# Cross attention: row maxima two groups ahead of their use, and POOL's division and addition of a batch in halves

## The chip, the cores and the metric

The kernel runs on one core of one Trainium2 chip. The metric is device time in microseconds (us) for one launch. A profile of one execution comes with it; times in it are counted from the start of its span.

## The reference

The program is two decoder layers on x of 8 batches, 256 tokens, 512 features: a gated linear recurrence, a cross attention, a mixture of experts, a self attention, a channel attention against a context and a second mixture of experts, each added to x. Only the cross attention matters here:

```python
def _L0_xattn_ref(target, source, target_mask, source_mask, Wq, bq, Wk, bk, Wv, bv):
    q = jnp.einsum('oc,bct->bot', Wq, target) + bq[None, :, None]
    k = jnp.einsum('oc,bcs->bos', Wk, source) + bk[None, :, None]
    v = jnp.einsum('oc,bcs->bos', Wv, source) + bv[None, :, None]
    # 16 heads of 16 channels, t and s of 512
    dot = jnp.einsum('bhdt,bhds->bhts', q, k) / math.sqrt(HEAD_DIM)
    mask = target_mask[:, :, :, None] * source_mask[:, :, None, :]
    dot = mask * dot - (1.0 - mask) * NEG
    amap = jax.nn.softmax(dot, axis=-1) * mask
    out = jnp.einsum('bhts,bhds->bhdt', amap, v)
...
x = x + _L0_xattn_ref(_layernorm(x), ctx_2048, mask, mask, ...)
```

## The kernel before

A stage ahead of this one projects queries, keys and values and writes them to DRAM: queries and keys each in three bf16 parts, whose products together keep the precision of float32. `cross_attend` (from L711) is the stage that the diff touches. It works in groups of four heads: 4 groups make a batch, 8 batches make 32 groups (`N_GROUPS`). Each group has slots in SBUF for its query stack `q`, key stack `k` and values `v`, eight slots in a ring.

A group is computed twice. First `scores_for_max` (L880) makes its 16 tiles of scores with query rows on the partitions, and VectorE reduces each to the negative row maximum (L967). There are three PSUM banks for these tiles, so TensorE may be three tiles ahead of VectorE. The 16 maxima of each row are transposed by TensorE (`max_transpose`, L874), read by ScalarE (`read_max`, L1014), split by POOL into three bf16 parts (`split`, L1045) and sent by three DMAs on POOL's queue into three more rows of the group's query stack (`place_max`, L1059, the DMAs L1066). Later `scores` (L906) makes the scores a second time, transposed and with those rows, so that the maximum is already subtracted; ScalarE takes the exponential (L1026), and `values` (L896) multiplies with the values and with columns of ones, which yields the softmax's sums.

TensorE interleaves the two: in the turn of group n it does the scores and values of n and the scores for the maxima of group n + `AHEAD`. Ahead of the turn it waits until the maxima of n have landed (L923). The transposition in that turn, ahead of its second quarter, is that of the group before the one whose maxima are being made, so POOL's `place_max` in turn n serves group n + `AHEAD` - 1. Before the first turn, the maxima of `AHEAD` groups are made alone; in the last `AHEAD` turns there are none to make.

The softmax's division and the residual are done once a batch, one batch late. In a batch's first turn ScalarE reads out the last group of the batch before into `total` (L1012). SyncE then sends the sums to a compact tile `den` (`spread_sums`, L813), VectorE takes the reciprocal between the maxima of two groups (`inverse`, L972, after the first group's), SyncE writes the inverses to DRAM (L819) and spreads them into `inv` (`spread_inverses`, L824), POOL multiplies (`divide`, L1072, after the second group's `place_max`) and adds to x (`add_residual`, L1078, after the third group's). SyncE stores that x (`store_x`, L806), waits for the store, and loads the x of the next batch but one into the same tile (`load_x`, L801).

SyncE's order is written out by hand in one queue, for each batch: load of a group, `spread_sums`, load, `spread_inverses`, load, load, `store_x`, `load_x`. A load is nine DMAs (L792 to L797), six groups ahead. Its first four batches after the first are a loop of two turns; the rest is unrolled. The last batch's division and addition are VectorE's (L994, L997).

Of the kernel before, what the change touches and what calls it, by code (L numbers as in the profile page):

```python
# [18 lines left out]
ALU = mybir.AluOpType  # L19
# [690 lines left out]

def cross_attend(nc, x_in, mask_den, q_parts, k_parts, q_mask, k_mask, v_aug, inverses, ident_dram, x_out):  # L711

    AHEAD = 3
    SLOTS = 2 * GROUPS
    LOADED = 6
    TILES = GROUP * S_TILES
# [5 lines left out]
    with Stage(nc, "xatt") as st:  # L722
# [60 lines left out]
        with nc.Block() as block:  # L783
            @block.sync
            def _(sp):
# [15 lines left out]
                        sp.dma_start(x[s][ROW_TILE * h:ROW_TILE * h + HD], x_view[b, h]).then_inc(x_loaded[s], 16)  # L801

                def store_x(b, s):
                    sp.wait_ge(x_done, 2 + b + 1)
                    for h in range(GROUP):
                        sp.dma_start(out_view[b, h], x[s][ROW_TILE * h:ROW_TILE * h + HD]).then_inc(x_stored[s], 16)  # L806

# [8 lines left out]
                def spread_inverses(b):  # L816

                    sp.wait_ge(inv_done, b + 1)
                    sp.dma_start(inverses[b].rearrange("h (j c) -> (h j) c", j=ROW_TILE), den[:]).then_inc(inv_stored, 16)  # L819
                    sp.wait_ge(inv_stored, 16 * (b + 1))  # L820
                    sp.wait_ge(ratio_done, 1 + b)
                    sp.sem_inc(sp_seen, 1)
                    for h in range(GROUP):
                        sp.dma_start(inv[ROW_TILE * h:ROW_TILE * h + HD].rearrange("p g t -> p (g t)"),  # L824
                                     inverses[b, h:h + 1].to_broadcast([HD, GROUPS * D])).then_inc(inv_loaded, 16)
# [174 lines left out]
            @block.scalar  # L1000
            def _(act):
                rows = P // (GROUP * GROUPS)
                for n in range(GROUP * GROUPS):
                    act.dma_start(m_den[n * rows:(n + 1) * rows], mask_den).then_inc(m_den_loaded, 16)
                act.sem_inc(exp_done, 2)
                act.sem_inc(out_read, 1)

                def read_out(b, s, g):
                    act.wait_ge(out_full, 2 + S_TILES * (GROUPS * b + g + 1))
                    if g == 0:  # L1010
                        act.wait_ge(x_done, b + 1)
                    nc.scalar.activation(total[s][:, g], out_ps[:], ACT.Copy).then_inc(out_read, 1)  # L1012

                def read_max(m, g):  # L1014

                    act.wait_ge(mT_full, 2 + m + 1)
                    act.wait_ge(mT_split, m)
                    nc.scalar.activation(m_full[:], s1_ps[0:TILES, s1_bank(g, MAX_AT), 0:P], ACT.Copy).then_inc(mT_read, 1)

                def batch(b, s, first):  # L1020
                    for g in range(GROUPS):
                        n = GROUPS * b + g
                        for u in range(UNITS):
                            act.wait_ge(out_full, S_TILES * n + u // 2 + 1)
                            act.wait_ge(s2_full, UNITS * n + u + 1)
                            nc.scalar.activation(probs[:, u % 4], s2_ps[:, u % 2], ACT.Exp).then_inc(exp_done, 1)  # L1026
                            if u == 2 and (not isinstance(b, int) or n + AHEAD <= N_GROUPS):
                                read_max(n + AHEAD - 1, (g + AHEAD) % GROUPS)
                            if u == 1:
                                if g > 0:  # L1030
                                    read_out(b, s, g - 1)
                                elif not first:
                                    read_out(b - 1, 1 - s, GROUPS - 1)

                for m in range(AHEAD - 1):
                    read_max(m, m + 1)
                by_batch(act, batch, 3)
                read_out(B - 1, 1, GROUPS - 1)

            @block.gpsimd  # L1040
            def _(pool):
                pool.sem_inc(x_done, 2)
                pool.sem_inc(ratio_done, 1)

                def split(n, g):  # L1045
# [20 lines left out]
                        pool.dma_start(q[slot][MAX_ROW + j:MAX_ROW + j + 1].rearrange("j h (t p) -> j (h t) p", p=P),  # L1066
                                       m_part[part % 2][:, j]).then_inc(m_loaded, 16)

                def divide(b, s):
                    pool.wait_ge(inv_loaded, 16 * GROUP * (b + 1))  # L1070
                    pool.sem_inc(ratio_seen, 1)
                    nc.gpsimd.tensor_tensor(total[s][:], total[s][:], inv[:], ALU.mult).then_inc(ratio_done, 1)  # L1072

                def add_residual(b, s):
                    pool.wait_ge(ratio_done, b + 2)
                    pool.wait_ge(x_loaded[s], 8 * GROUP * (b - s + 2))
                    pool.sem_inc(ratio_seen, 1)
                    nc.gpsimd.tensor_tensor(x[s][:], x[s][:], total[s][:], ALU.add).then_inc(x_done, 1)  # L1078

                def batch(b, s, first):  # L1080
                    for g in range(GROUPS):
                        m = GROUPS * b + g + AHEAD - 1
                        if not isinstance(b, int) or m < N_GROUPS:
                            place_max(m, g + AHEAD - 1, (GROUPS * s + g + AHEAD - 1) % SLOTS)
                        if not first and g == 1:
                            divide(b - 1, 1 - s)
                        if not first and g == 2:
                            add_residual(b - 1, 1 - s)

                for s in range(SLOTS):  # L1090
                    nc.gpsimd.memset(k[s][96:P], 1.0).then_inc(consts, 1)
# [1292 lines left out]
```

## Time and profile before

| | |
|---|---|
| median of 3 runs | 2037.8 us (2036.83 to 2038.59) |
| the profiled execution | 2034.35 us, its span 2032.7 us |
| busy over the span | TensorE 87%, VectorE 48%, ScalarE 32%, POOL 25% |
| cross attention | some 300 to 737 us of the span |

TensorE's busy time counts pipelined matmuls whose ends are modelled. POOL's and SyncE's DMA issues are not counted as busy. "Idle before" an instruction is the idle time of its engine, put down to what ended it.

### The profile page before, as it was taken

How to read it: one execution, taken by the hardware profiler on the slowest of the kernel's cores; microseconds unless marked ns; L12 is line 12 of the kernel's file. 1: busy time of each engine (PE TensorE's matmuls, PEld its weight loads, DVE VectorE, ACT ScalarE, POOL GpSimd, SP SyncE). 2: the span in 40 equal slices, each digit the busy share in tenths (PEclk: the TensorE clock that was granted, in tenths of full speed). 3: DMA queues.
4: the chain of work that ended last, by engine and by line, in shares of the span. 5: the costliest groups of instructions: out<-in, count | busy, mean ns of one | idle time of the engine just before them, and what ended most of it. 6: DMA issues, size and time to landing. Idle time of an engine off the chain costs nothing. (4 is left out here: it accounts for less than half of the span.)

```text
span 2032.7 us, 37977 instructions
## 1 busy us (share of the span) xinstructions
PE 1774.1 (87%) x13228; PEld 1106.6 (54%) x13228; DVE 974.9 (48%) x1877; ACT 650.8 (32%) x1181; POOL 501.3 (25%) x622
## 2 busy tenths in 40 slices
PE   6994857999999915999949999987979999999987
PEld 5882421222222214788847677653434448888876
DVE  4566967888888444122224455545654211111111
ACT  3561431777777811422211111101211102222211
POOL 1001334244444311322221212200010112333342
PEclk9996985999999956999979999988989999999999
DMA  3014879587885266344321111104242027485662
GB/s 127 13 40 171 265 244 172 111 129 125 140 136 83 44 191 235 131 149 155 99 84 33 41 36 46 36 12 161 93 138 106 21 73 213 109 241 148 151 134 37
DMA packets 137205, 237.35 MB, mean 117 GB/s; under 512 B 24240, under 2 KB 70248, under 8 KB 136480
## 3 DMA queue, kind: packets, MB, share of 16 engines
q1 hardware_dynamic: 93520, 149.30, 28.9%
q0 software_dynamic: 24208, 61.59, 12.2%
q10 hardware_dynamic: 19392, 25.43, 3.5%
q8 instruction: 41, 0.67, 0.1%
q14 instruction: 44, 0.36, 0.1%
HBM read 166.04 MB, written 69.57 MB: 116 GB/s over the span
## 5 line engine op out<-in xcount | busy, mean ns | idle before, releaser
L1928 PEld LDWEIGHTS moe_gu_ps<-moe_xsT,moe_wgu 128*128 128x128 f32 (+1 forms) x3104 | 359.0, 188 | 44.4 <-issue 43.3
L1928 PE MATMUL moe_gu_ps<-moe_xsT,moe_wgu 128*128 128x128 f32 (+1 forms) x3104 | 362.1, 276 | 5.1 <-issue 4.5
L967 DVE TENSOR_REDUCE xatt_neg_max<-xatt_s_ps 128x1 f32<-128x512 f32 x512 | 318.6, 684 | 70.9 <-PE xatt_s_ps L893 70.6
L1026 ACT ACTIVATE xatt_probs<-xatt_s_ps 128x1024 f32<-128x1024 f32 x256 | 251.0, 1020 | 93.8 <-PE xatt_s_ps L910 93.7
L893 PE MATMUL xatt_s_ps<-xatt_k,xatt_q 102*128 102x512 bf16 x512 | 186.3, 406 | 33.9 <-DMA xatt_v<-v_aug 29.9
L2171 DVE TENSOR_TENSOR moe_act_t<-moe_gate,moe_gu_ps 128x128 f32<-128x128 f32 (+1 forms) x194 | 55.5, 287 | 275.8 <-ACT moe_gate L2002 275.8
L1936 PE MATMUL moe_y_ps<-moe_wd,moe_act_t 128*128 128x512 f32 (+1 forms) x388 | 181.4, 598 | 6.1 <-DVE moe_act_t L2171 6.1
L2002 ACT ACTIVATE moe_gate<-moe_gu_ps 128x128 f32<-128x128 f32 (+1 forms) x194 | 53.7, 277 | 388.9 <-PE moe_gu_ps L1928 388.8
L910 PE MATMUL xatt_s_ps<-xatt_q,xatt_k 105*128 105x512 bf16 x512 | 152.8, 381 | 0.8 <-ACT xatt_probs L1026 0.2
L893 PEld LDWEIGHTS xatt_s_ps<-xatt_k,xatt_q 102*128 102x128 bf16 x512 | 40.8, 98 | 196.4 <-DVE xatt_neg_max L967 115.5
L2176 DVE TENSOR_SCALAR moe_y<-moe_y_ps,moe_slot_weight 128x512 f32 x77 | 57.8, 751 | 186.7 <-PE moe_y_ps L1936 164.1
L902 PE MATMUL xatt_out_ps<-xatt_probs,xatt_v 128*32 128x512 f32 x1024 | 136.4, 604 | 0.7 <-ACT xatt_probs L1026 0.7
L2220 POOL DMA_INDIRECT moe_ring<-moe_xn,moe_slot_token x92 | 89.6, 974 | 105.7 <-DVE moe_slot_row L2186 33.3
L1936 PEld LDWEIGHTS moe_y_ps<-moe_wd,moe_act_t 128*128 128x128 f32 (+1 forms) x388 | 68.4, 192 | 63.5 <-issue 38.9
L2236 POOL DMA_INDIRECT out<-moe_y,moe_slot_row x32 | 50.7, 1585 | 176.6 <-DVE moe_y L2176 95.5
L1878 PE MATMUL moe_gu_ps<-moe_ring,moe_wgu 128*128 128x512 f32 (+1 forms) x192 | 86.1, 609 | 1.2 <-ACTq L1976 1.2
L910 PEld LDWEIGHTS xatt_s_ps<-xatt_q,xatt_k 105*128 105x128 bf16 x512 | 48.5, 98 | 64.1 <-ACT xatt_probs L1026 13.6
L1836 PE MATMUL moe_y_ps<-moe_ident,moe_ring 128*128 128x128 f32 x128 | 24.3, 352 | 53.6 <-DMA moe_rw<-in_moe_router 39.7
L1510 PE MATMUL cattn_s_ps<-cattn_xn,cattn_src 128*128 128x512 f32 x128 | 57.9, 607 | 13.0 <-DMA cattn_src<-in_ctx 13.0
L1991 ACT ACTIVATE moe_xs<-moe_ring 128x512 f32 (+1 forms) x81 | 50.3, 621 | 45.1 <-POOLq L2225 33.9
L1214 PE MATMUL sattn_q_ps<-sattn_xT,attn_wq 128*128 128x128 f32 x512 | 63.7, 285 | 0.9 <-ACT sattn_xT L1287 0.9
L293 PE MATMUL lru_gates_ps<-lru_xT,lru_wi 128*128 (+1 forms) x256 | 62.1, 386 | 1.7 <-ACTq L318 1.7
(252 smaller groups left out, 2464.2 us busy)
## 6 DMA issues: line engine op xcount, KB each, us to landing
moe_wd<-in_moe_w_down SPq DMA_DIRECT2D x24, 512.0 KB, 7.4
moe_wgu<-in_moe_w_gate SPq DMA_DIRECT2D x16, 704.0 KB, 5.0
moe_wgu<-in_moe_w_up SPq DMA_DIRECT2D x16, 704.0 KB, 7.5
y_rows<-moe_y POOLq DMA_DIRECT2D x37, 256.0 KB, 2.3
v_aug<-xproj_v_out POOLq DMA_DIRECT2D x8, 1024.0 KB, 5.9
xatt_v<-v_aug SPq DMA_DIRECT2D x32, 256.0 KB
moe_xn<-moe_ring ACTq DMA_DIRECT2D x8, 1024.0 KB, 9.9
k_parts<-xproj_part ACTq DMA_DIRECT2D x16, 384.0 KB, 6.7
```

The source lines that it names most:

```text
L293: mm = nc.tensor.matmul(gates_ps[:, e, g], w[:, c, e * P:(e + 1) * P], xT[:, c, bass.ds(i * STEP, STEP)], start=(c == 0), stop=(c == DC - 1))
L893: nc.tensor.matmul(s1_ps[:, s1_bank(g, job)], q[slot][0:MAX_ROW, h, t * P:(t + 1) * P], k[slot][0:MAX_ROW, h, :], start=True, stop=True).t ...
L902: mm = nc.tensor.matmul(out_ps[at, :], v[slot][:, t, at], probs[:, 2 * (t % 2) + h // 2, h % 2], start=(t == 0), stop=(t == S_TILES - 1), ...
L910: mm = nc.tensor.matmul(s2_ps[:, pair, r], k[slot][0:DEPTH, h, t * P:(t + 1) * P], q[slot][:, h, :], start=True, stop=True)
L967: nc.vector.tensor_reduce(neg_max[g % 2][:, j:j + 1], s1_ps[:, bank], AX.X, ALU.max, negate=True).then_inc(max_done, 1)
L1026: nc.scalar.activation(probs[:, u % 4], s2_ps[:, u % 2], ACT.Exp).then_inc(exp_done, 1)
L1214: mm = nc.tensor.matmul(out[:, m * P:(m + 1) * P], w[:, c, m * P:(m + 1) * P], xT[s][:, c], start=(c == 0), stop=(c == DC - 1))
L1510: mm = nc.tensor.matmul(s_ps[:, e], src[s][:, c, e * P:(e + 1) * P], xn[s][:, c], start=(c == 0), stop=(c == CC - 1))
L1878: mm = nc.tensor.matmul(gu_ps[0:size, 2 * (m % 2) + g], sgu[:, g, c, at:at + size], xT[:, c, b * BLK:(b + 1) * BLK], start=(c == 0), stop= ...
L1928: mm = nc.tensor.matmul(gu_ps[0:size, m, g * P:(g + 1) * P], wgu[s][:, g, c, at:at + size], xsT[:, c], start=(c == 0), stop=(c == DC - 1))
L1936: mm = nc.tensor.matmul(y_ps[:, 0], act_t[0:size, m], wd[s][0:size, m], start=(m == 0), stop=(m == FT - 1))
L2220: pool.indirect_dma_start(ring[:, at:at + D], None, xn_rows[:, :], bass.IndirectOffsetOnAxis(ap=slot_token[:, n:n + 1], axis=0)).then_inc( ...
```

## The change

`AHEAD` becomes 2, so the maxima of a group are made two turns ahead of its scores. POOL's division and addition each work on halves of the batch's four groups: the two divisions follow `place_max` of the second and the third group, both additions follow `place_max` of the fourth. The semaphores count halves.

```diff
-    AHEAD = 3
+    AHEAD = 2
...
                 def store_x(b, s):
-                    sp.wait_ge(x_done, 2 + b + 1)
+                    sp.wait_ge(x_done, 4 + 2 * b + (2 if not isinstance(b, int) or b + 1 < B else 1))
...
-                    sp.wait_ge(ratio_done, 1 + b)
+                    sp.wait_ge(ratio_done, 1 + 2 * b)
...
                     if g == 0:
-                        act.wait_ge(x_done, b + 1)
+                        act.wait_ge(x_done, 2 * b + 2)
...
-                pool.sem_inc(x_done, 2)
+                pool.sem_inc(x_done, 4)
...
-                def divide(b, s):
+                HALF = GROUPS // 2
+
+                def divide(b, s, half):
+                    at = slice(HALF * half, HALF * (half + 1))
                     pool.wait_ge(inv_loaded, 16 * GROUP * (b + 1))
                     pool.sem_inc(ratio_seen, 1)
-                    nc.gpsimd.tensor_tensor(total[s][:], total[s][:], inv[:], ALU.mult).then_inc(ratio_done, 1)
-
-                def add_residual(b, s):
-                    pool.wait_ge(ratio_done, b + 2)
+                    nc.gpsimd.tensor_tensor(total[s][:, at], total[s][:, at], inv[:, at], ALU.mult).then_inc(ratio_done, 1)
+
+                def add_residual(b, s, half):
+                    at = slice(HALF * half, HALF * (half + 1))
+                    pool.wait_ge(ratio_done, 2 * b + half + 2)
                     pool.wait_ge(x_loaded[s], 8 * GROUP * (b - s + 2))
                     pool.sem_inc(ratio_seen, 1)
-                    nc.gpsimd.tensor_tensor(x[s][:], x[s][:], total[s][:], ALU.add).then_inc(x_done, 1)
+                    nc.gpsimd.tensor_tensor(x[s][:, at], x[s][:, at], total[s][:, at], ALU.add).then_inc(x_done, 1)
...
-                        if not first and g == 1:
-                            divide(b - 1, 1 - s)
-                        if not first and g == 2:
-                            add_residual(b - 1, 1 - s)
+                        if not first and g in (1, 2):
+                            divide(b - 1, 1 - s, g - 1)
+                        if not first and g == 3:
+                            for half in range(2):
+                                add_residual(b - 1, 1 - s, half)
```

## Rows read from the trace of the kernel before

**Rows 1.** Busy time by stretch: its us, PE, PEld, DVE, ACT, POOL, clock, DMA.
```profile
437.00:484.00 47.00, 46.60 (x260) 13.93 (x260) 40.50 (x66) 33.85 (x41) 20.60 (x30) 1.00 0.85 134
```

**Rows 2.** Timeline of ScalarE's read-outs near the end: start, us, engine, line, operation.
```profile
695.63 0.60 ACT L1012 ACTIVATE xatt_total<-xatt_out_ps 128x512 f32<-128x512 f32 x1
704.15 0.60 ACT L1012 ACTIVATE xatt_total<-xatt_out_ps 128x512 f32<-128x512 f32 x1
```

**Rows 3.** Timeline of one group, a batch's fourth, and the next one's start.
```profile
425.71 0.60 PE L910 MATMUL xatt_s_ps<-xatt_q,xatt_k 105*128 105x512 bf16 x2
430.52 0.28 POOL L1050 CAST xatt_m_part<-xatt_m_full 16x128 bf16<-16x128 f32 x1 [3.28 <-ACT xatt_m_full L1018]
432.82 1.48 POOL L1066 DMA_DIRECT2D xatt_q<-xatt_m_part  x3 [0.58 <-POOL xatt_m_part L1057]
437.36 0.60 PE L910 MATMUL xatt_s_ps<-xatt_q,xatt_k 105*128 105x512 bf16 x2
```

**Rows 4.** Timeline, from POOL's addition to VectorE's reciprocal, batches 1 and 2 counted from 0.
```profile
422.69 4.55 POOL L1078 TENSOR_TENSOR xatt_x<-xatt_x,xatt_total 128x2048 f32<-128x2048 f32 x1
441.25 2.63 SPq L813 DMA_DIRECT2D xatt_den<-xatt_total  x4
450.21 0.55 DVE L972 RECIPROCAL xatt_den<-xatt_den 128x64 f32<-128x64 f32 x1
```

**Rows 5.** Timeline of the stage's start.
```profile
314.54 29.50 DVE L967 TENSOR_REDUCE xatt_neg_max<-xatt_s_ps 128x1 f32<-128x512 f32 x48 [23.24 <-PE xatt_s_ps L893]
341.60 1.48 POOL L1066 DMA_DIRECT2D xatt_q<-xatt_m_part  x3 [3.49 <-DMA xatt_q<-xatt_m_part]
342.71 1.06 PE L910 MATMUL xatt_s_ps<-xatt_q,xatt_k 105*128 105x512 bf16 x2
```

**Rows 6.** Landings of L1066: all 96; the first three; then groups near 374, 597, 691.
```profile
DMA to landing us min/median/max: 1.5/4.0/12.1
DMA to landing us min/median/max: 9.2/9.3/11.1
DMA to landing us min/median/max: 2.1/2.5/2.6
DMA to landing us min/median/max: 7.2/7.4/7.4
DMA to landing us min/median/max: 2.6/2.9/3.2
```

**Rows 7.** Timeline of SyncE's queue: where its loop goes round, and without that.
```profile
480.41 1.88 SPq L801 DMA_DIRECT2D xatt_x<-x  x4
488.01 0.34 SPq L792 DMA_DIRECT2D xatt_q<-q_parts  x1
...
522.68 2.67 SPq L806 DMA_DIRECT2D x<-xatt_x  x4
528.61 1.86 SPq L801 DMA_DIRECT2D xatt_x<-x  x4
530.77 0.33 SPq L792 DMA_DIRECT2D xatt_q<-q_parts  x1
...
535.25 2.53 SPq L813 DMA_DIRECT2D xatt_den<-xatt_total  x4
```

**Rows 8.** Landings of the denominators (L813), issued near 493, 535 and 676.
```profile
DMA to landing us min/median/max: 2.5/2.7/3.4
DMA to landing us min/median/max: 5.1/5.4/5.7
DMA to landing us min/median/max: 1.8/1.9/1.9
```

**Rows 9.** Busy time by stretch around a start and an end of matmuls.
```profile
345.00:346.00 1.00, 1.00 (x4) 0.15 (x1) 0.51 (x2) 0.99 (x2) 0.00 (x0) 0.50 1.12 154
346.00:347.00 1.00, 1.00 (x5) 0.30 (x4) 1.00 (x3) 1.00 (x3) 0.00 (x0) 0.98 1.15 172
712.00:716.00 4.00, 0.00 (x0) 0.00 (x0) 0.00 (x0) 0.60 (x1) 0.00 (x0) 0.83 0.04 8
```

## The prediction

> **What bounds the kernel now.** I read three things in this order: the busy time by stretch, the timeline of one group and of one batch in the cross attention, and the landings of the transfers that the change touches. Nothing outside that stage (from 300 to 737 us in the trace) is edited, so the rest of the span is taken over as it is.
>
> In the steady part TensorE is the bound: it is busy 46.60 of 47.00 us, a batch of four groups, at full clock, while VectorE is busy 40.50, ScalarE 33.85 and POOL 20.60 [rows 1]. So whatever makes TensorE wait there is added to the span, and no engine has to catch up afterwards that could give it back. After the last maxima a group has only scores, exponentials and values: the read-outs of two such groups come 8.52 us apart [rows 2]. A steady group takes 11.65 us (425.71 to 437.36) [rows 3].
>
> Within a group, counted from its first scores at 425.71: POOL splits the transposed maxima from +4.8 and issues the three small transfers from +7.1 to +8.6, and the next group's first scores follow at +11.65 [rows 3]. Those three transfers carry the maxima of group n+2, not n+1, so they have a whole group more than this to land. With two groups of lead they carry the maxima that TensorE waits for at +11.65.
>
> Within a batch a second chain runs (G0 is the start of a batch's first group, 437.36 here): POOL's addition ends at 427.24 (422.69 + 4.55); SyncE then stores x, waits for the store, loads the next x, issues the nine transfers of a group's load, and only then the denominators' transfers, at 441.25; VectorE takes the reciprocal at 450.21, G0 + 12.85, without having waited [rows 4]. All of SyncE's part is one queue in program order: load of group 0, `spread_sums`, load of group 1, and so on. VectorE's reciprocal stands between the maxima of two groups, so if the sums are late, all maxima behind it are late, the three banks of scores stay full, and TensorE stands.
>
> **The change part by part.**
>
> *One group less of lead (`AHEAD` 2).* It takes one group of maxima alone out of the start and one group of scores alone out of the end, and adds one combined group. Alone, 48 reductions took 29.50 us, 9.83 a group [rows 5]. So ideally -9.83 - 8.52 + 11.65 = -6.7 us. But group 0 needs its own maxima. Their three transfers, issued while the first loads fill the DMA engines, took 9.2 to 11.1 us [rows 6]. They landed at about 341.0: the next issue, at 341.60, had waited on them [rows 5], and an issue follows what it waited for by 0.58 [rows 3]. Scores now start at 342.71 [rows 5]. With two groups of maxima, begun at 314.54 with VectorE's first, TensorE would be done by about 333.5 (9.83 before its scores now), and would then stand until 341.0. So the start yields 342.7 - 341.0 = 1.7, not 9.8: the sum of this part is -1.7 + 11.65 - 8.52 = **+1.4** (bounds -6.7 and +1.4).
>
> *The maxima's landing comes onto the path.* The third transfer is issued at about +8.1, so a landing of up to 11.65 - 8.1 = 3.5 us is free; above that TensorE waits. The 96 transfers landed in 1.5 to 12.1 us, median 4.0 [rows 6]. Of the 28 steady groups, from the one whose worst landing was 2.6 (at 374) to the last, with 3.2, the worst landing lay between 1.5 and 7.4 [rows 6]; what lies above 3.5, taken over all 28, adds up to 31 us. That holds if the transfers go on meeting the same loads. They won't quite: the loads that SyncE issues shift (next part). The last group of a batch should then meet no load, the first one's wait falls inside the VectorE stall below, the second meets the inverses and a load (about 2 us a batch), the third the tail of a load (about 0.7). I take 2.7 for each of four batches, 3.7 for batch 1, which keeps its old order, 2.5 for the start and 0.5 for the end: **+17** (bounds 5 and 31).
>
> The Trainium skill, in "DMA: Bandwidth & Descriptors", section "Anatomy of one DMA — SWDGE (gpsimd) path", gives such a transfer a nearly constant cost of about 2 us for its size. By it every landing would fit into the 3.5 us and this part would be nothing, an estimate from that page; the trace's median of 4.0 [rows 6] speaks against it wherever loads are in flight.
>
> *The addition moves from the third group to the fourth.* POOL's order in the fourth group is now `place_max`, then both halves of the addition. `place_max` ends at +8.6 of that group, the two halves take 4.6 together (halves of the 4.55 row), so x is ready at +13.25, which is G0 + 1.6, where it was ready at G0 - 10.1 before [rows 3, 4]. SyncE's queue behind `store_x` moves with it. From the addition's end to the denominators' issue took 14.0 us ahead of batch 2's first waits [rows 4] (batches are counted from 0) and 12.7 two batches later (from 522.5, just ahead of SyncE's first store at 522.68, to 535.25) [rows 7]; the last of the four transfers is issued 1.9 later and, behind a load, lands after about 5.7; the shortest landing is 1.9 [rows 8]. VectorE wants them at G0 + 12.85, 11.25 after the addition's end. So the waits are: batch 2, 14.0 + 1.9 + 5.7 - 11.25 = 10.4. Batches 4, 5 and 6, 12.7 + 7.5 - 11.25 = 9.0 each, 27. Batch 3 comes after SyncE's loop goes round, where 5.7 us lie between the end of the load of x (480.41 + 1.88) and the next load instead of 0.3 (528.61 + 1.86 to 530.77) [rows 7], with a landing of 3.4 [rows 8]: 12.7 + 5.4 + 1.9 + 3.4 - 11.25 = 12.1. Batch 7 has no load in front (530.77 to 535.25, 4.5 less): 12.7 - 4.5 + 3.8 - 11.25 = 0.8. Batch 1 has no store ahead of it. Together **+50**; with the shortest landing everywhere 34.
>
> *The clock behind those waits.* TensorE would stand some 9 us five times. In this trace its granted clock fell to half within the 4 us after its last matmul (mean 0.83 over 712 to 716), and after the start of scores at 342.7 it was still 0.50 at 345 to 346 and 0.98 at 346 to 347 [rows 9]. 3.3 us at half clock lose 1.65, five times: **+8** (bounds 0, if the clock holds, and 15, if it takes twice as long).
>
> *The halves.* The division takes the same time in two pieces, now after `place_max` of the second and of the third group. POOL is idle more than half of each batch [rows 1], so the pieces cost nothing as long as each ends before the next split; the first half can start only when the inverses land, which also move behind the late denominators, but the groups move by the same amount. Were that cover gone, a half (2.3 us) would hold up the next maxima once a batch, 14 us in all. The residual of the last batch is VectorE's, as before.
>
> Sum: 1.4 + 17 + 50 + 8 = 76 us. The profiled execution took 2034.35 us (span 2032.7 and 1.65 around it), so it would become 2110; the median shown, 2037.8, lies 3.45 above it, and a median would be about 2114.
>
> **The rivals.**
> - *Only VectorE's stall is paid.* If the maxima land in time because the shifted loads leave them alone, the 17 fall away: +59, 2097. For it: landings of 1.5 exist; against it: a median of 4.0 [rows 6]. The page named above speaks for this one.
> - *Only the maxima's landing is paid.* If SyncE makes up the delay, say because the store of x and the sums fall into its idle time, the sum is 1.4 + 17 to 31: 2056 to 2070. Against it: the sums stand behind `store_x` in one queue, and in the rows SyncE goes from the load of x to the load and on to the sums without a pause [rows 7].
> - *Faster:* the lead was longer than needed. If group 0's maxima land by 333.5 and every later one within 3.5 us, and the denominators are in VectorE's reach by G0 + 12.85, the shorter start and end are all that is left, -6.7: 2031. It decides only if the chain behind the addition, 20.2 us in the rows, fits into 11.25. For it speaks only that SyncE and POOL have idle time.
> - *Worse:* late maxima, held up by a half division each batch (14) on top of all waits at their upper ends, 1.4 + 31 + 50 + 15 + 14: about 2149.
>
> **How the numbers follow.** The whole sum (2114) 0.62, VectorE's stall alone (2097) 0.16, the landing alone (2063) 0.10, worse (2149) 0.06, faster 0.04, no difference 0.02. About 0.2% (4 us) is what a measurement of this kernel can tell from no change. The low end takes the lower bounds, -6.7 + 5 + 34 + 0 = 32, 2070; the high end the upper ones, 1.4 + 31 + 50 + 15 = 97, with half of a held-up division, 2142. That leaves out the landing alone, faster and no difference below and most of worse above, under 2 in 10. Slower 0.94, same 0.02, faster 0.04.
>
> **What would show it.** First scores at about 341 instead of 342.7. VectorE's reciprocals of batches 2 to 6 with 7 to 12 us of idle time ended by the denominators' transfer, that of batch 1 with none. SyncE's `store_x` 1.6 us after the first scores of a batch. Waits of TensorE's scores on the maxima's transfers, 0 to 4 us each, most in a batch's second group. Granted clock below 1 behind each long wait. If the reciprocals don't wait, the main step is wrong; if they wait less than 4 us, its size is.

## The result and the profile after

The changed kernel took 2122.2 us (median of 4 runs, 2119.48 to 2123.34) against 2037.3 us (2034.68 to 2038.59) for the kernel before: a ratio of 1.0415 [1.0398, 1.0431], 85 us slower. The forecast was 2114 within 2070 to 2142. The profiled execution took 2123.34 us with a span of 2121.7; against 2034.35 and 2032.7 that is 89.0 us more, where the sum said 76.

The page's first part, busy time with its share of the span and the number of instructions:

```profile
PE 1787.8 (84%) x13228; PEld 1109.5 (52%) x13228; DVE 977.5 (46%) x1877; ACT 651.5 (31%) x1181; POOL 503.6 (24%) x636
```

TensorE's share fell from 87% to 84%. The first thing that the forecast asked for is VectorE's reciprocals, one a batch. In the timeline of VectorE (start, duration, engine, line, operation, and in brackets the idle time ahead with what ended it) the reciprocal of batch 1, the first row, doesn't wait, and those of batches 2 to 7 do; before, none did, as in [rows 4]:

```profile
411.28 0.54 DVE L972 RECIPROCAL xatt_den<-xatt_den 128x64 f32<-128x64 f32 x1
473.62 0.55 DVE L972 RECIPROCAL xatt_den<-xatt_den 128x64 f32<-128x64 f32 x1 [9.52 <-DMA xatt_den<-xatt_total]
536.52 0.55 DVE L972 RECIPROCAL xatt_den<-xatt_den 128x64 f32<-128x64 f32 x1 [11.13 <-DMA xatt_den<-xatt_total]
596.59 0.55 DVE L972 RECIPROCAL xatt_den<-xatt_den 128x64 f32<-128x64 f32 x1 [8.94 <-DMA xatt_den<-xatt_total]
657.55 0.55 DVE L972 RECIPROCAL xatt_den<-xatt_den 128x64 f32<-128x64 f32 x1 [9.00 <-DMA xatt_den<-xatt_total]
719.59 0.55 DVE L972 RECIPROCAL xatt_den<-xatt_den 128x64 f32<-128x64 f32 x1 [8.87 <-DMA xatt_den<-xatt_total]
769.77 0.55 DVE L972 RECIPROCAL xatt_den<-xatt_den 128x64 f32<-128x64 f32 x1 [1.41 <-DMA xatt_den<-xatt_total]
```

The chain in front of the first of these waits, from the timelines of POOL and of SyncE's queue: the two halves of the addition, the store of x, the transfers of the sums. The rows of before that answer to them are [rows 4].

```profile
448.15 4.69 POOL L1082 TENSOR_TENSOR xatt_x<-xatt_x,xatt_total 128x1024 f32<-128x1024 f32 x2
...
453.00 2.67 SPq L806 DMA_DIRECT2D x<-xatt_x  x4
...
465.59 2.45 SPq L813 DMA_DIRECT2D xatt_den<-xatt_total  x4
```

The addition ends at 452.84, the store follows at once, and the sums go out 12.75 us after the addition's end. VectorE was ready for them at 473.62 - 9.52 = 464.1, before their first transfer was issued.

TensorE's waits in the stage, by line and what was waited for (total us, times, longest), and VectorE's for the denominators. L893 makes scores for the maxima and waits for a free bank, that is, for VectorE; L910 makes the scores of the use and waits for the maxima:

```profile
DVE xatt_den L972 <- DMA xatt_den<-xatt_total: 48.9, 6, 11.1
PE xatt_s_ps L893 <- DVE xatt_neg_max L967: 47.9, 7, 11.3
PE xatt_s_ps L910 <- issue: 14.0, 3, 7.5
PE xatt_s_ps L910 <- DMA xatt_q<-xatt_m_part: 13.0, 9, 3.2
```

And the single waits of TensorE, from its timeline; one of the five stalls behind VectorE is shown, and every wait of 0.6 us or more on the maxima:

```profile
342.05 1.01 PE L910 MATMUL xatt_s_ps<-xatt_q,xatt_k 105*128 105x512 bf16 x2 [7.53 <-issue]
360.54 1.01 PE L910 MATMUL xatt_s_ps<-xatt_q,xatt_k 105*128 105x512 bf16 x2 [6.00 <-issue]
411.37 0.60 PE L910 MATMUL xatt_s_ps<-xatt_q,xatt_k 105*128 105x512 bf16 x2 [1.12 <-DMA xatt_q<-xatt_m_part]
426.42 0.60 PE L910 MATMUL xatt_s_ps<-xatt_q,xatt_k 105*128 105x512 bf16 x2 [3.22 <-DMA xatt_q<-xatt_m_part]
...
475.29 0.61 PE L893 MATMUL xatt_s_ps<-xatt_k,xatt_q 102*128 102x512 bf16 x1 [9.32 <-DVE xatt_neg_max L967]
487.70 0.60 PE L910 MATMUL xatt_s_ps<-xatt_q,xatt_k 105*128 105x512 bf16 x2 [1.59 <-DMA xatt_q<-xatt_m_part]
...
563.06 0.60 PE L910 MATMUL xatt_s_ps<-xatt_q,xatt_k 105*128 105x512 bf16 x2 [1.16 <-DMA xatt_q<-xatt_m_part]
...
610.92 0.60 PE L910 MATMUL xatt_s_ps<-xatt_q,xatt_k 105*128 105x512 bf16 x2 [1.88 <-DMA xatt_q<-xatt_m_part]
...
672.90 0.60 PE L910 MATMUL xatt_s_ps<-xatt_q,xatt_k 105*128 105x512 bf16 x2 [2.65 <-DMA xatt_q<-xatt_m_part]
...
710.23 0.60 PE L910 MATMUL xatt_s_ps<-xatt_q,xatt_k 105*128 105x512 bf16 x2 [0.61 <-DMA xatt_q<-xatt_m_part]
```

The two waits put down to "issue" at 342.05 and 360.54 are the first and the second group: the maxima that land while the first loads fill the DMA engines. (The first of them lies ahead of the first scores of the use and is part of the start below.)

Last, the granted clock. Busy time by stretch (length, then busy time of PE, PEld, DVE, ACT and POOL with the number of instructions, the granted clock, the DMA share and GB/s), around one stall behind VectorE and around the wait at 487.70:

```profile
469.00:471.00 2.00, 0.00 (x0) 0.00 (x0) 0.00 (x0) 0.00 (x0) 0.00 (x0) 0.50 1.15 207
...
475.00:477.00 2.00, 1.71 (x5) 0.77 (x6) 2.00 (x4) 0.21 (x1) 0.00 (x0) 0.50 0.65 97
477.00:479.00 2.00, 2.00 (x8) 0.50 (x10) 1.01 (x3) 1.68 (x3) 0.70 (x2) 0.50 0.02 5
479.00:481.00 2.00, 2.00 (x14) 0.57 (x7) 1.13 (x3) 0.39 (x2) 1.27 (x4) 0.96 1.19 197
...
487.00:489.00 2.00, 1.30 (x6) 0.50 (x6) 0.67 (x2) 0.66 (x1) 0.30 (x1) 1.00 1.11 165
489.00:491.00 2.00, 2.00 (x10) 0.29 (x10) 0.91 (x2) 1.41 (x3) 0.00 (x0) 0.60 0.20 38
491.00:493.00 2.00, 2.00 (x7) 0.80 (x6) 1.29 (x2) 0.79 (x2) 0.00 (x0) 0.55 0.50 137
```

Behind the long stall TensorE works until about 479 at 0.50, that is at 1.2 of 2.4 GHz. Behind the wait of 1.59 us it first goes on at full clock and then runs four microseconds at 0.55 to 0.60, with no further wait in them.

**Where the 89 us are.** The stage from the first scores for the maxima to the end of the last read-out took 398.75 us before and 485.40 after: 86.65 of the 89 lie in it. In both traces I counted, from the first scores of the use on, TensorE's idle time, and, in steps of half a microsecond, its busy time times one minus the granted clock, which is the most that full clock could have saved:

| part of the stage | before | after | difference | predicted |
|---|---|---|---|---|
| first scores for the maxima to first scores of the use | 28.86 | 26.72 | -2.1 | -1.7 |
| TensorE idle behind VectorE (L893) | 1.2 | 47.9 | +46.7 | +50 |
| TensorE idle for maxima (6.0 at 360.54, 13.0 later) | 0 | 19.0 | +19.0 | +17 |
| busy time lost to half clock | 1.7 | 22.5 | +20.8 | +8 |
| rest, what remains (the forecast has one combined group for one of scores alone) | | | +2.3 | +3.1 |

The five differences add up to 86.7. One term is off by more than a few microseconds: the clock. Its price can also be read from the turns, counted from a group's first scores to the next group's. An undisturbed turn takes 11.65 us, and a batch's second one, with the reciprocal in it, 12.13, as in these rows of TensorE's timeline of before:

```profile
449.02 0.60 PE L910 MATMUL xatt_s_ps<-xatt_q,xatt_k 105*128 105x512 bf16 x2
461.14 0.60 PE L910 MATMUL xatt_s_ps<-xatt_q,xatt_k 105*128 105x512 bf16 x2
```

The ten turns in which the clock fell are, beyond that and their waits, some 16 us longer in all (0.6 to 2.7 each). So the count of lost busy time overstates the price of the clock, and the remainder holds correspondingly more than +2.3.

### The profile page after: what moved, and what is told of

Read it like the earlier page. It is cut to its first block and busy times, and to the rows that moved or that the text cites. A ratio compares the mean times of both kernels' runs of the same rounds, so it can differ in the third digit from the quotient of the medians.

```text
span 2121.7 us, 38018 instructions
## 1 busy us (share of the span) xinstructions
PE 1787.8 (84%) x13228; PEld 1109.5 (52%) x13228; DVE 977.5 (46%) x1877; ACT 651.5 (31%) x1181; POOL 503.6 (24%) x636
## 5 line engine op out<-in xcount | busy, mean ns | idle before, releaser
L893 PE MATMUL xatt_s_ps<-xatt_k,xatt_q 102*128 102x512 bf16 x512 | 190.3, 412 | 79.3 <-DVE xatt_neg_max L967 48.7
L910 PE MATMUL xatt_s_ps<-xatt_q,xatt_k 105*128 105x512 bf16 x512 | 160.7, 398 | 27.6 <-issue 14.0
L893 PEld LDWEIGHTS xatt_s_ps<-xatt_k,xatt_q 102*128 102x128 bf16 x512 | 41.4, 99 | 243.0 <-DVE xatt_neg_max L967 151.2
L902 PE MATMUL xatt_out_ps<-xatt_probs,xatt_v 128*32 128x512 f32 x1024 | 142.3, 629 | 0.7 <-ACT xatt_probs L1026 0.7
L910 PEld LDWEIGHTS xatt_s_ps<-xatt_q,xatt_k 105*128 105x128 bf16 x512 | 49.7, 101 | 95.7 <-issue 37.6
L1050 POOL CAST xatt_m_part<-xatt_m_full 16x128 bf16<-16x128 f32 x32 | 8.9, 279 | 267.7 <-ACT xatt_m_full L1018 267.7
```

What stands on the lines that cost most here:

```text
L893: nc.tensor.matmul(s1_ps[:, s1_bank(g, job)], q[slot][0:MAX_ROW, h, t * P:(t + 1) * P], k[slot][0:MAX_ROW, h, :], start=True, stop=True).t ...
L902: mm = nc.tensor.matmul(out_ps[at, :], v[slot][:, t, at], probs[:, 2 * (t % 2) + h // 2, h % 2], start=(t == 0), stop=(t == S_TILES - 1), ...
L910: mm = nc.tensor.matmul(s2_ps[:, pair, r], k[slot][0:DEPTH, h, t * P:(t + 1) * P], q[slot][:, h, :], start=True, stop=True)
```

## The experiments

Each was timed beside the kernel before on the same chip; its median there is given where a ratio is. "Lost to half clock" is counted as in the table above.

**1. The lead alone.** The kernel before with one line changed:

```
-    AHEAD = 3
+    AHEAD = 2
```

> The kernel before with AHEAD 2 alone; division and addition whole, in the second and third turn. Theory (the addition's later turn is the main cost): the reciprocals don't wait, TensorE waits on the maxima's transfers for 14 to 31 us in all, a few short waits lower the clock, so +20 to +40 over the kernel before (2057 to 2077). Rival (the shorter lead itself is the main cost, and VectorE's wait only shows where it lands): nearly the whole +85, 2105 or more.

Measured: 2080.4 us against 2035.7, ratio 1.0219 [1.0195, 1.0244], 45 us slower. No reciprocal of a batch waits. TensorE's waits on the maxima (the "issue" row holds 7.9 ahead of the first scores, 6.9 ahead of the second group's, and 0.5):

```profile
PE xatt_s_ps L910 <- DMA xatt_q<-xatt_m_part: 23.1, 14, 3.6
PE xatt_s_ps L910 <- issue: 15.4, 3, 7.9
```

The landing costs 23.1 + 6.9 = 30.0 us here, close to the bound of 31 that the prediction gave for transfers that go on meeting the same loads, and not the 17 that it took. Lost to half clock: 16.5, that is +14.9. With the start (-1.8) and the exchange of groups (+3.1) that makes 46.2; the profile's stage is 46.1 longer. This is above the 20 to 40 that were expected, by the clock, and far below the rival's 85.

**2. The late addition alone.** The changed kernel with the old lead, so that only POOL's halves and their place remain:

```
-    AHEAD = 2
+    AHEAD = 3
```

> The changed kernel with AHEAD 3: only the halves and their later turns. Theory: six reciprocals wait 0.5 to 12 us, together 45 to 50, and the granted clock falls behind five of them, another 8 to 12, so +53 to +62 (2090 to 2100); no waits on the maxima's transfers. Rival (the lead): within 10 us of the kernel before.

Measured: 2091.8 us against 2035.7, ratio 1.0272 [1.0254, 1.0289], 56 us slower, as expected. Nothing waits for maxima, and the reciprocals wait as in the whole change (9.08, 11.02, 9.31, 9.40, 8.71 and 1.42):

```profile
DVE xatt_den L972 <- DMA xatt_den<-xatt_total: 48.9, 6, 11.0
```

So VectorE's stall comes from the place of the addition and not from the lead. The two parts by themselves cost 45 + 56 = 101 us, together 85: while VectorE is stalled, maxima land that TensorE would otherwise wait for. The waits on maxima are 30.0 alone and 19.0 together.

**3. The store behind the inverses.** The changed kernel, but SyncE stores x, and loads the next, one batch later and behind `spread_inverses`, so that the sums don't stand behind the addition:

```
                         if g == 1:
                             spread_inverses(b - 1)
-                    if not first:
-                        store_x(b - 1, 1 - s)
-                        if not known or b + 1 < B:
-                            sp.wait_ge(x_stored[1 - s], 8 * GROUP * (b + s))
-                            sp.sem_inc(sp_seen, 1)
-                            load_x(b + 1, 1 - s)
+                            if not known or b > 1:
+                                store_x(b - 2, s)
+                                sp.wait_ge(x_stored[s], 8 * GROUP * (b - s))
+                                sp.sem_inc(sp_seen, 1)
+                                load_x(b, s)
...
```

> The changed kernel, but SyncE stores x and loads the next x one batch step later, behind the inverses, so that nothing stands between the addition and the sums. Theory: the reciprocals don't wait any more although the addition stays in the fourth turn; what is left are the maxima's landings, so +15 to +40 over the kernel before, 2052 to 2077. Rival (POOL's later addition itself holds up the maxima, or the lead does): 2100 or more.

Measured: 2092.0 us against 2035.7, ratio 1.0274 [1.0257, 1.0291], 56 us slower: a miss. The mechanism is as said, since no reciprocal waits any more, but TensorE waits far longer for the maxima, 31.5 us beside the two waits at the start (8.2 and 6.1), and loses 19.9 to half clock:

```profile
PE xatt_s_ps L916 <- DMA xatt_q<-xatt_m_part: 31.5, 12, 5.9
```

Taking the one stall away gave 30 us back (2122 to 2092), not 50: part of what it hid came out.

**4. Both halves of the addition a turn earlier.** The changed kernel, with the addition back in the third group's turn:

```
-                        if not first and g == 3:
+                        if not first and g == 2:
                             for half in range(2):
                                 add_residual(b - 1, 1 - s, half)
```

> The changed kernel, but both halves of the addition in the third turn, behind the second half of the division. Theory: x is ready 2 to 3 us later than in the kernel before instead of 11.7, the reciprocals wait 0 to 2 us each, so +15 to +45, 2052 to 2082, near the run with the store moved. Rival (lead): 2100 or more.

Measured: 2094.7 us against 2035.7, ratio 1.0285 [1.0268, 1.0302], 59 us slower: a miss on the same side. Two reciprocals wait, 1.5 and 1.8 us, and the maxima take the place of the rest; 24.0 us are lost to half clock:

```profile
PE xatt_s_ps L910 <- DMA xatt_q<-xatt_m_part: 31.9, 14, 4.0
...
DVE xatt_den L972 <- DMA xatt_den<-xatt_total: 3.3, 2, 1.8
```

So the stall behind VectorE is removed, or all but 3.3 us of it, in two ways, and in both the kernel stays 56 to 59 us slower, 11 to 14 us above the lead alone. Run 4 differs from run 1 in the halves alone: the second half of the division now stands ahead of the addition in the third turn, so that x is ready 7.5 us ahead of the first scores of batch 2 instead of 9.9. SyncE's store and what follows it move with that, and the kernel is 14 us slower. Which of these transfers make the maxima wait 32 us here and 23 in run 1 isn't settled, as I didn't vary that by itself.

**5. The lead alone, without loads.** Run 1, but from the ninth group on SyncE counts a group's load as done without issuing its nine transfers, so stale stacks are used:

```
-                            load(b + ahead_b, ahead_g, (GROUPS * s + g + LOADED) % SLOTS)
+                            if first and g < 2:
+                                load(b + ahead_b, ahead_g, (GROUPS * s + g + LOADED) % SLOTS)
+                            else:
+                                for _ in range(LOADS_A_STEP):
+                                    sp.sem_inc(stacks_in[(GROUPS * s + g + LOADED) % SLOTS], 16)
```

> The first run (AHEAD 2 alone) with SyncE's loads of the groups from the ninth on left out, their semaphores counted up: those groups work on the data of the first eight, so only the time counts. Theory (the maxima's transfers are late because they share the DMA engines with the loads): landings of 1.5 to 2.5 us from the third group on, no waits on them beyond the start, so within -8 to +12 us of the kernel before, 2028 to 2048. Rival (the path from the transposition to the issue, 8.6 us, is itself too long for a lead of two, or the clock drops for another reason): 2060 or more.

Measured: 2053.3 us against 2038.0, ratio 1.0076 [1.0059, 1.0092], 15 us slower, a little above what was expected and below the rival. The maxima's waits:

```profile
PE xatt_s_ps L914 <- DMA xatt_q<-xatt_m_part: 3.7, 6, 0.8
```

And their landings from 380 us on:

```profile
DMA to landing us min/median/max: 1.5/1.6/4.3
```

In run 1 the landings over the same stretch were 1.5, 3.4 and 7.2. Without loads in flight, the waits fall from 23.1 to 3.7, none above 0.8, and the loss to half clock to 6.1. About 30 of run 1's 45 us are thus the loads; the rest is mostly the start, where the wait ahead of the second group (6.7) and a fall of the clock behind it remain.

**6. Loads behind the maxima.** The lead of two, with each load held until the maxima of the turn have landed, four groups loaded ahead instead of six, the sums sent ahead of the load, x loaded and stored at other places of the batch, and POOL's addition back in the third turn:

```
...
+                            sp.wait_ge(m_loaded, 16 * PARTS * (n + 2))
+                            sp.sem_inc(sp_seen, 1)
                             load(b + ahead_b, ahead_g, (GROUPS * s + g + LOADED) % SLOTS)
...
```

> The whole reference again: AHEAD 2, halves with the addition in the third turn, and SyncE's order made for the short lead: each load waits until the maxima of its turn have landed, runs four groups ahead instead of six, the first loads are four instead of six and the first two x come later, the sums go ahead of the load, x is stored behind the third load. Theory (what is late is late because of where the loads stand): group 0's maxima land near 333 instead of 341, the later ones mostly in time, no reciprocal waits: -7 to +15 of the kernel before, 2029 to 2051. Rival (a lead of two can't work at this transfer time): 2070 or more.

Measured: 2060.9 us against 2038.0, ratio 1.0112 [1.0095, 1.013], 23 us slower: a miss. The first scores come 18.99 us after the first scores for the maxima, where before they took 28.86, but the maxima still wait:

```profile
PE xatt_s_ps L917 <- DMA xatt_q<-xatt_m_part: 20.2, 13, 2.9
```

With the loads out of the way, two other transfers of SyncE are in it: in the batch that I looked at, the inverses were spread at 506.41 and the maxima sent at 507.75 landed after 4.5 to 5.0 us; x was loaded at 517.75 and the maxima sent at 520.50 landed after 4.8 to 5.0.

**7. Matmuls in the stall.** Run 2 with 36 matmuls more (7.93 us) in the second turn of batches 2 to 6, whose results are overwritten, to keep TensorE busy while VectorE waits:

```
+    EXTRA = 36
...
+                                if g == 1 and t == 0 and (not known or 1 < b < B - 1):
+                                    pe.wait_ge(exp_done, UNITS * n + 3)
+                                    for _ in range(EXTRA):
+                                        nc.tensor.matmul(s2_ps[:, 0, 0], k[slot][0:DEPTH, 0, 0:P], q[slot][:, 0, :],
+                                                         start=True, stop=True)
...
```

> The second run (AHEAD 3, late addition) with 36 more matmuls of 512 columns, some 7.8 us at full clock, put where TensorE stands in the second turn of batches 2 to 6; their result is overwritten by the next scores. Theory (the low clock behind the stalls costs about 14 us of that run beside the 49 of waiting): the waits of the reciprocals stay, the granted clock stays at 1.00 behind them, and the time falls by 8 to 14 us, to 2078 to 2084. Rival (the stall alone costs what is measured; the clock's fall is only seen beside it): same or slower, 2090 to 2096.

Measured: 2089.8 us against 2037.2, ratio 1.0256 [1.0241, 1.027]; run 2 had 1.0272, so some 3 us less and not the 8 to 14 that were expected. The intervals of the two ratios overlap, so by the time alone this could be the rival, no gain at all; what a fall of the clock costs has to be read from the turns. First run 2 by stretch, at the stall of batch 4:

```profile
576.00:580.00 4.00, 0.00 (x0) 0.00 (x0) 0.00 (x0) 0.00 (x0) 0.00 (x0) 0.69 1.08 195
...
584.00:588.00 4.00, 4.00 (x15) 0.79 (x14) 1.56 (x3) 2.13 (x3) 1.82 (x5) 0.53 0.50 100
```

Then this kernel there, and last at the stall of batch 2:

```profile
578.00:582.00 4.00, 4.00 (x20) 1.84 (x19) 0.00 (x0) 0.00 (x0) 0.00 (x0) 1.00 1.05 200
582.00:586.00 4.00, 2.83 (x14) 0.99 (x12) 3.46 (x7) 1.07 (x2) 0.00 (x0) 1.00 0.67 129
...
466.00:470.00 4.00, 3.97 (x14) 0.89 (x15) 1.95 (x3) 1.89 (x3) 2.06 (x6) 0.57 0.47 97
```

In batches 4, 5 and 6 the matmuls cover the stall and the clock holds. The turn then takes 21.05, 21.54 and 21.38 us, which is the undisturbed 12.13 and the reciprocal's wait (8.82, 9.32, 9.16) and 0.1; in run 2 the same turns took 23.58, 23.42 and 22.90 with waits of 9.31, 9.40 and 8.71, which leaves 1.9 to 2.1 over. So one fall of the clock behind a stall costs about 2 us there, where the count of lost busy time says 2.3 to 2.6. In batches 2 and 3 the wait itself grew (10.03 and 12.63, from 9.08 and 11.02), gaps of 2.1 and 4.7 us stayed, and the clock fell all the same, as the last row shows. Three times 2 saved and 2.6 of longer waits leave the 3.

**8. The inverses behind the maxima too.** Run 6, with `spread_inverses` behind the landing of the turn's maxima, x stored in a batch's first turn and loaded in its third, and POOL's division and addition a turn later:

```
...
+                            store_inverses(b - 1)
+                        if not known or n + 1 < N_GROUPS:
+                            sp.wait_ge(m_loaded, 16 * PARTS * (n + 2))
+                            sp.sem_inc(sp_seen, 1)
+                        if not first and g == 1:
                             spread_inverses(b - 1)
...
```

> The sixth run with SyncE's order thinned further: the inverses are spread behind the landing of the second turn's maxima, x is loaded behind the third load, stored behind the next batch's first load; POOL divides in the third and fourth turn and adds in the fourth. Theory (what was left there, 24 us of waits and some 15 us of clock, came from the inverses and the x in flight when maxima were sent): waits on the maxima under 8 us in all, clock low only at the start, so -7 to +6 of the kernel before, 2029 to 2043. Rival (some transfer is always in the way, or a lead of two is lost anyway): 2055 or more.

Measured: 2049.5 us against 2037.2, ratio 1.0062 [1.0047, 1.0077], 12 us slower; a little more than expected, half of run 6. Its six runs took 2044.8 to 2052.6, the profiled one 2046.1. The reciprocals don't wait. What is left on the maxima comes at a batch's start, where the transfers of the fourth turn meet the load of x (landings of 4.1 to 5.9): the first row below, and one wait of 1.7 that the trace puts down to "issue". Behind that one the clock fell, the only fall after the start's; behind the longest wait, of 2.34, it stayed at 1.00, as TensorE's row and the stretches from there on show:

```profile
PE xatt_s_ps L924 <- DMA xatt_q<-xatt_m_part: 8.4, 7, 2.3
...
479.64 0.60 PE L924 MATMUL xatt_s_ps<-xatt_q,xatt_k 105*128 105x512 bf16 x2 [2.34 <-DMA xatt_q<-xatt_m_part]
...
479.00:483.00 4.00, 3.36 (x19) 1.06 (x19) 1.88 (x3) 2.49 (x3) 2.09 (x1) 1.00 0.54 116
483.00:487.00 4.00, 3.97 (x22) 1.23 (x20) 3.37 (x7) 2.81 (x4) 1.64 (x5) 1.00 0.99 153
```

**9. The load of x split.** Run 8, with x loaded in two pieces in the third and the fourth turn, and the store of the last batch but one ahead of the last sums:

```
-                            load_x(b, s)
+                            load_x(b, s, (0, 1))
+                        if g == 3:
+                            load_x(b, s, (2, 3))
...
```

> The eighth run with the load of x in two parts, two of its four transfers behind the third load and two behind the fourth, and the store of the last but one x ahead of the last sums. Theory (what was left there was a wait of 1.1 to 2.3 us a batch on the fourth turn's maxima, which met the load of x): those waits go, 5 to 9 us less than the eighth run, so -6 to +6 of the kernel before, 2031 to 2043. Rival (the rest comes from the order as a whole): 2046 or more.

Measured: 2037.0 us against 2035.4, ratio 1.0009 [1.0000, 1.0018]: no change that could be measured, as expected. The clock is 1.00 in every stretch from 340 us to the stage's end, and of the waits this is left:

```profile
PE xatt_s_ps L926 <- DMA xatt_q<-xatt_m_part: 5.1, 7, 1.6
```

This kernel has both parts of the change, a lead of two and POOL's addition in the fourth turn. They are thus not by themselves what costs the 85 us; the order of SyncE's transfers around them, and how many go ahead, is. Nor do they gain: the first scores come 9.9 us sooner than before, and 3.1 of that go for the exchange of groups, 5.1 for idle time and 0.7 for a longer stretch at half clock at the start; the stage as a whole is 1.1 us longer, so some 2 us more go to something that I haven't placed. This is the best version with the short lead, and it doesn't beat the kernel before.

**10. The changed kernel without loads.** The edit of run 5 in the changed kernel: from the ninth group on no stacks are loaded, all else is as changed.

> The changed kernel with SyncE's loads of the groups from the ninth on left out as in the fifth run: those groups work on the data of the first eight. Theory (the wait of the reciprocals is made of SyncE's queue: the store, the load of x, the load of a group, the sums and their landing): without the load, 4.5 us, and with a free landing, 3.8 instead of 7.5, the five waits fall from 9 to 11 us to 0 to 3 us, and with them the clock's falls, so 2045 to 2065. Rival (POOL's late addition alone makes them late): they stay above 6 us, 2085 or more.

Measured: 2061.6 us against 2035.4, ratio 1.0129 [1.0113, 1.0144], 26 us slower, within what was expected. The reciprocals of batches 2 to 7 wait 1.4 to 2.1 us each, 10.0 together, instead of 48.9 (two of the six):

```profile
461.71 0.55 DVE L976 RECIPROCAL xatt_den<-xatt_den 128x64 f32<-128x64 f32 x1 [1.56 <-DMA xatt_den<-xatt_total]
...
511.33 0.55 DVE L976 RECIPROCAL xatt_den<-xatt_den 128x64 f32<-128x64 f32 x1 [2.13 <-DMA xatt_den<-xatt_total]
```

The addition is as late as in the changed kernel. So VectorE's stall is the late addition together with the load that stands between the store of x and the sums in SyncE's queue and is in flight beside the sums. Both count: in batch 2 the sums go out 8.75 us after the addition's end instead of 12.75, and have landed 4.06 us after their first issue instead of 8.01. Of the 85 us, 59 hang on the loads.

## Why the prediction was right, and where it missed

**The addition a turn later (+50).** Right in place, cause and size. The waits were forecast as 10.4, 12.1, three of 9.0, and 0.8, with none in batch 1; they were 9.52, 11.13, 8.94, 9.00, 8.87 and 1.41, with none in batch 1. SyncE's store came 1.8 us after the batch's first scores (453.00 against 451.17), where 1.6 was said. Run 2 shows that this part alone makes the stall, run 10 that it is made of what lies behind the addition, SyncE's queue and the landing of the sums, runs 3 and 4 that it goes, or all but goes, when the queue or the addition is moved back. The rival of the landing alone falls with it.

**The maxima's landing (+17).** It came to 19.0 in the changed kernel, and the rival of VectorE's stall alone falls with it. Of this, 6.0 lies at the second group, for which 2.5 had been set aside, and 13.0 later, where the sum had 15.0, so the closeness of the whole is in part luck: two misses of opposite sign. The longest waits of batches 1, 2, 4 and 5 end the second group's turn, as was said; that of batch 3 ends the third's. The longest was 3.22, within the 0 to 4 that were said. The cause, loads in flight, is shown by runs 1 and 5: without the loads these transfers land in 1.6 us in the median, with them in 3.4. The wait at the second group stays in run 5 (6.7), which keeps the first loads; it is gone in runs 6, 8 and 9, where fewer stand ahead of it.

The Trainium skill ("DMA: Bandwidth & Descriptors", section "Anatomy of one DMA — SWDGE (gpsimd) path") puts the fixed part of such a transfer at about 2 us whatever its size. The traces agree where no loads are in flight (1.6 in the median, run 5) and not beside loads (3.4, and up to 7.2, run 1), and there the measurement decides.

**The start and the groups (+1.4).** The start gave -2.1, 0.4 more than the -1.7 of the sum; the exchange of groups can't be told from what else is in the remainder of +2.3. Runs 6, 8 and 9 show that the bound behind it, 9.8 us sooner, is there to be had once the first maxima don't meet loads: 18.98 to 18.99 us instead of 28.86. (9.83 before 342.71 is 332.9 and not the 333.5 of the prediction; with the landing at 341.0 nothing hung on that.)

**The halves (0).** As far as POOL's own time goes, this holds: in batch 2 of the changed kernel POOL has nothing to do for 6.72 and 5.40 us between the first and the second half of the division and the next split, and "worse", the rival with a division that holds up the maxima, did not come. But the halves can cost through what they put off: run 4, which differs from run 1 in them alone, is 14 us slower. In the changed kernel the addition's later turn sets that time, and no run takes the halves out of it.

**The clock (+8, bounds 0 to 15): the step that failed.** The prediction let TensorE fall to half clock "five times", once behind each stall of VectorE, at 1.65 us. The rows show ten falls beside that of the start. The five behind the stalls lost 1.93, 2.90, 1.88, 2.12 and 1.82 us of busy time, 10.7 together, and run 7 prices such a fall at about 2 us by covering it. The other five, 9.8 us together, come behind the landing waits, which the prediction counted as idle time alone: behind the second group's start (2.98) and behind the waits of 3.22, 1.59, 1.88 and 2.65 us (1.7 each). Behind the waits of 1.12, 1.16 and 0.61 the clock stayed at 1.00. So the number of falls was off by a factor of two. The upper bound of 15, which only doubled their length, was passed by 6 by this count, and by 1 if the price is read from the turns (some 16). By the count the term is 12.8 above its forecast; the others differ by -3.3 (the stall), +2.0 (the landing), -0.4 and -0.8, and 2.4 lie outside the stage, which makes up the 13 us by which the profiled execution exceeded the sum.

Run 7 had been expected to save 8 to 14 us; the count of lost busy time, taken as the price, was too high there too. What decides whether a short wait brings a fall stays open. Its length alone doesn't: the clock fell behind a wait of 1.57 us in run 1 and stayed at 1.00 behind waits of 1.58 in run 9 and 2.34 in run 8.

**What the sum can't say.** The terms hold for the whole change, and not as prices of its parts: 45 and 56 us alone, 85 together, and 56 to 59 with the stall taken away. The prediction had the direction of it (the first group's wait "falls inside the VectorE stall"). How much the one hides of the other in runs 3 and 4 stays open.

## What to carry to other kernels

Before an operation is moved back by a turn, follow the queue behind the thing that waits for it to the last transfer in it, and compare that time with what the reader of that transfer has: here 20 us of queue against 11 gave 9 us a batch, readable from the trace of before. A shorter lead is paid in landings beside other transfers, so their order is settled first; with the loads and the inverses held behind the small transfers and the load of x split, the same lead cost nothing (run 9), and with the loads held alone still 23 us (run 6). And where TensorE bounds, the price of a short wait is the wait and, often, a fall of the clock, not the wait alone.

## What the runs showed of the hardware

- In the changed kernel the clock fell behind a wait of 1.59 us, and only after TensorE had gone back to work: at 487 to 489 it was 1.00, at 489 to 493 it was 0.55 to 0.60 with TensorE busy throughout. The turn behind that wait took 13.10 us instead of 11.65, so the fall cost 1.45 us, nearly as much as the wait.
- The length of a wait did not decide by itself whether the clock fell: it did behind 1.57 us (run 1) and 1.59 (the changed kernel), and it did not behind 1.58 (run 9) and 2.34 (run 8).
- Three transfers of 4 KB on POOL's queue landed in 1.6 us in the median with no loads in flight (run 5), in 3.4 beside loads (run 1), and in 4.5 to 5.0 beside the spread of the inverses or the load of x (run 6); the size of the small transfer wasn't what set its time.
